# Layer 2 of a four-layer network: every token tile through the sorted expert slots, no routed expert dense

**Trace summary.** How to read it: one execution, slowest core, us unless ns; L and a number is a source line. 1 busy time by engine, 2 the same in 40 slices (tenths; PEclk the granted TensorE clock), 3 DMA queues, 4 the chain that set the end, 5 groups by cost and what they waited for, 6 DMA issues and landing times. The chain is left out here.

```text
span 1146.6 us, 23809 instructions
## 1 busy us (share of the span) xinstructions
PE 1048.1 (91%) x7372; PEld 757.9 (66%) x7372; DVE 886.3 (77%) x2332; ACT 599.1 (52%) x1266; POOL 629.8 (55%) x942
## 2 busy tenths in 40 slices
PE   7999987999998889999999998999999999999664
PEld 5666565566665679857777776778975777666513
DVE  3888847899998658677788887666767888878497
ACT  3555532566554325455555553234437777667476
POOL 2555545433254745278766767863407777786310
PEclk8999988899999889999999999999999999999865
DMA  7998020000000125500000000114500000000002
GB/s 199 374 399 338 1 84 1 2 2 2 4 28 24 36 73 153 153 19 22 19 20 21 25 19 26 32 56 109 153 1 21 22 20 22 19 13 1 1 0 74
DMA packets 71555, 74.16 MB, mean 65 GB/s; under 512 B 9866, under 2 KB 57492, under 8 KB 71316
## 3 DMA queue, kind: packets, MB, share of 16 engines
q1 hardware_dynamic: 65300, 60.13, 16.4%
q0 software_dynamic: 6144, 12.64, 3.8%
HBM read 26.97 MB, written 45.78 MB: 63 GB/s over the span
## 5 line engine op out<-in xcount | busy, mean ns | idle before, releaser
L1314 DVE TENSOR_REDUCE nmax<-S 128x16 f32<-128x1024 f32 (+1 forms) x128 | 139.4, 1089 | 75.1 <-PE S L2066 49.0
L812 POOL TENSOR_TENSOR arena<-arena,zinv 128x1024 f32<-128x1024 f32 (+1 forms) x96 | 155.0, 1615 | 63.1 <-DVE zinv L1408 62.5
L2066 PEld LDWEIGHTS OX<-arena,pT 128*128 128x128 f32 x1280 | 150.2, 191 | 45.7 <-issue 45.0
L2066 PE MATMUL OX<-arena,pT 128*128 128x128 f32 x1280 | 165.0, 280 | 6.1 <-ACT pT L1009 5.7
L1009 ACT ACTIVATE pT<-PT 128x512 f32<-128x512 f32 x224 | 123.5, 596 | 53.6 <-PE PT L2167 53.0
L1374 DVE TENSOR_TENSOR arena<-S,nmax 128x1024 f32<-128x1024 f32 (+1 forms) x128 | 136.0, 1062 | 0.2 <-issue 0.2
L2167 PE MATMUL PT<-ident,arena 128*128 128x128 f32 x896 | 123.8, 279 | 7.4 <-POOL arena L812 7.2
L1023 ACT ACTIVATE arena<-arena 128x1024 f32<-128x1024 f32 (+1 forms) x128 | 120.9, 945 | 14.3 <-DVE arena L1374 13.3
L2167 PEld LDWEIGHTS PT<-ident,arena 128*128 128x128 f32 x896 | 100.7, 142 | 38.9 <-POOL arena L812 29.3
L755 POOL TENSOR_TENSOR inverse<-moments,eps 128x2 f32<-128x2 f32 (+1 forms) x111 | 21.9, 197 | 185.7 <-DVE moments L1369 132.9
L763 POOL TENSOR_TENSOR inverse<-inverse,neg_half 128x2 f32<-128x2 f32 (+1 forms) x148 | 99.1, 669 | 11.8 <-POOL inverse L755 0.2
(11 more groups left out here) (387 smaller groups left out, 2442.8 us busy)
## 6 DMA issues: line engine op xcount, KB each, us to landing
x_sorted<-q_in SPq DMA_DIRECT2D x37, 387.0 KB, 5.0
y_sorted<-q_in SPq DMA_DIRECT2D x37, 384.0 KB, 4.8
arena<-x_sorted SPq DMA_DIRECT2D x62, 129.0 KB, 2.5
y_sorted<-arena SPq DMA_DIRECT2D x62, 128.0 KB, 2.1
x<-in_x SPq DMA_DIRECT2D x4, 512.0 KB, 7.9
out<-x SPq DMA_DIRECT2D x8, 256.0 KB, 2.3
moe_flat<-y_sorted,pos POOLq DMA_INDIRECT x96, 2.6
moe_flat<-in_L_gate_up_T SPq DMA_DIRECT2D x1, 1280.0 KB, 6.4
```

Of the source, the lines that this page charges most:

```text
L812: pool.tensor_tensor(pr, pr, z, ALU.mult).then_inc(s.probs_done, 1)
L1314: dve.tensor_reduce(nmax[:, p, 0:H], S[p][:, 0:W].rearrange("p (h k) -> p h k", h=H), AX.X, ALU.max, negate=True).then_inc(s.max_done, 1)
L2066: return pe.matmul(out, lhsT, rhs, start=start, stop=stop)
```

**Old kernel.**

| | before |
|---|---|
| median of 3 runs | 1149.65 us |
| profiled execution, its own time | 1148.79 us |
| span of the profile | 1146.6 us |
| mean granted TensorE clock | 0.953 |
| TensorE busy | 1048.1 us (91%) |
| VectorE busy | 886.3 us (77%) |
| ScalarE busy | 599.1 us (52%) |
| GpSimd busy | 629.8 us (55%) |

**Computes.**

```
scores = softmax(xt @ gate_w.T)
_, idx = top_k(scores + gate_bias, 2)
weights = take_along_axis(scores, idx, axis=1)
y = 0
for e in range(8):
    gate_e = sum(where(idx == e, weights, 0), axis=1)
    h = silu(xt @ w1[e].T) * (xt @ w3[e].T)
    y = y + gate_e[:, None] * (h @ w2[e].T)
z = silu(xt @ sw1.T) * (xt @ sw3.T) @ sw2.T
return y + z
```

**Modification.** In layer 2 all 32 tiles are sparse, with 39 slots in place of 31, and only the shared expert stays dense: 16 steps in place of 32. Twelve stand ahead of the slots (g 0 to 5) and four behind (g 7, then g 6). The fourth group of eight tiles is routed by VectorE behind the first shared steps (`LATE_ROUTING`), ranked at step 4, and the slots are counted at steps 5 to 7. GpSimd scatters groups 0 and 1 in the attention, four scatters to a step for four steps where it was two for eight, and groups 2 and 3 beside the shared steps. In layer 3 all tiles are gathered, eight steps ahead in place of two, and the three opening steps stand behind steps 1 to 3 of the last four. The buffers in memory grow to 288 x 128 rows and are filled at the start by 36 larger transfers each in place of 37. The token rows of tiles 24 to 31 use a buffer that held layer 2's raw weights.

```diff
-OPENING_EXPERT = {1: {4: -5, 5: -4, 6: -3}, 2: {4: -5, 6: -4, 8: -3}}
-FOLD_EXPERT = {0: 0, 2: 1, 4: 2, 6: 3}
-BIAS_EXPERT = 3
-
-SPARSE = 24
+OPENING_BEHIND = {1: {0: -5, 1: -4, 2: -3}, 2: {1: -5, 2: -4, 3: -3}}
+FOLD_BEHIND = {1: {0: 0, 2: 1, 4: 2, 6: 3}, 2: {0: 0, 1: 1, 2: 2, 3: 3}}
+BIAS_BEHIND = 3
+
 RG = 8
+ROTATED = 24
+SPARSE = {1: 24, 2: 32}
+SPARSE0 = {1: 0, 2: 24}
+RANKED = {1: 3, 2: 4}
+RANKED0 = {1: 0, 2: 3}
 SLOT = 2 * P
-CAP = SPARSE * P + SLOT
-SLOTS = 2 * SPARSE * P // SLOT + EXPERTS - 1
+CAP = SPARSE[2] * P + SLOT
+SLOTS = {l: 2 * SPARSE[l] * P // SLOT + EXPERTS - 1 for l in (1, 2)}
+SLOTS0 = {1: 0, 2: SLOTS[1]}
+SLOT_TABLE = 40
 ROW = D + 1
 X_RING, Y_RING = 10, 4
 KEYS1_RING = 8
...
+LATE_ROUTING = [[(0, 0), (0, 1)],
+                [(1, 2), (1, 3), (2, 0), (2, 1), (2, 2), (2, 3)],
+                [(3, 0), (3, 1), (3, 2), (3, 3), (4, 0), (4, 1)],
+                [(4, 2), (4, 3), (5, 0), (5, 1), (5, 2), (5, 3)],
+                [(6, 0), (6, 1), (6, 2), (6, 3), (7, 0), (7, 1)],
+                [(7, 2), (7, 3), (8, 0), (8, 1), (8, 2)]]
+LATE_RANK, LATE_COUNTS = 4, (5, 6, 7)
+GATHER_LEAD, ADD_LEAD, ADDED_AT = {2: 2, 3: 8}, {2: -1, 3: 5}, {2: RG, 3: 0}
...
-SORTED = EXPERTS * CAP + (EXPERTS - 1) * SLOT
-FILL_X, FILL_Y, FILLS = 774, 768, 37
+SORTED = 288 * P
+FILL_X, FILL_Y, FILLS = 1032, 1024, 36
...
+SHARED_ORDER = (0, 1, 2, 3, 4, 5, 7, 6)
+
+
 def dense_steps(l):
 
-    groups = [(6, range(8)), (7, range(8))] if l == 1 else [(g, (8, 9)) for g in range(6)] + [(6, range(10)), (7, range(10))]
+    groups = [(6, range(8)), (7, range(8))] if l == 1 else [(g, (8, 9)) for g in SHARED_ORDER]
     k, a, out = (0, 0, []) if l == 1 else (16, 16, [])
     for g, experts in groups:
...
-    return [d for d in DENSE[l] if (d.g == GROUPS - 1 and (l == 2 or d.e >= 4)) == last]
+    return [d for d in DENSE[l] if (d.g == 7 and d.e >= 4 if l == 1 else d.g >= 6) == last]
...
+                        if a.l == 2 and t == -2:
+                            last_rows_stored(1)
+                        if 0 <= t + GATHER_LEAD[a.l] < SPARSE[a.l - 1]:
+                            gather_first(a.l - 1, t + GATHER_LEAD[a.l])
+                    if a.l == 1 and t >= SCATTER_FROM[1]:
+                        scatter(1, (t - SCATTER_FROM[1]) // 8, (t - SCATTER_FROM[1]) % 8, (0,))
+                    late = (t - SCATTER_FROM[2]) % 8 if a.l == 2 and t >= SCATTER_FROM[2] else 8
+                    if late < 4:
+                        scatter(2, (t - SCATTER_FROM[2]) // 8, 2 * late)
...
-            pending = [(1, v) for v in range(LAST - SCATTER_FROM[2] - 8, 8)] + [(2, v) for v in range(8)]
-            for g in range(2, 8):
+            for g in range(2, 6):
+                scatter(2, 2, 2 * (g - 2))
                 pool.wait_ge(s.gu_done, k0[2] + 2 * (g - 1))
                 split_tokens(2, g)
-                if g < 6:
-                    scatter(2, *pending[g - 2])
-            for k, v in pending[4:]:
-                scatter(2, k, v)
+                scatter(2, 2, 2 * (g - 2) + 1)
+            for v in range(8):
+                scatter(2, 3, v)
+            pool.wait_ge(s.gu_done, k0[2] + 12)
+            split_tokens(2, 7)
             slots(2)
+            pool.wait_ge(s.slot_gu, SLOTS0[2] + SLOTS[2])
+            split_tokens(2, 6)
+            last_rows_stored(2)
+            for n in range(OPENING[0] + GATHER_LEAD[3]):
...
+                    if between and a.l == 3:
+                        between()
...
-                        if a.l in (2, 3) and t + 4 >= RG:
-                            dve.wait_ge(s.sparse_added, SPARSE * (a.l - 2) + t + 4 - RG + 1)
+                        if a.l in (2, 3) and t + 4 >= ADDED_AT[a.l]:
+                            dve.wait_ge(s.sparse_added, SPARSE0[a.l - 1] + t + 4 - ADDED_AT[a.l] + 1)
...
+                    n = t + ADD_LEAD[a.l] if a.l > 1 else -1
+                    adds = a.l in (2, 3) and 0 <= n < SPARSE[a.l - 1]
+                    if adds:
+                        xt, k = tokens(n + ADDED_AT[a.l]), SPARSE0[a.l - 1] + n + 1
+                        landed = 16 * (SPARSE0[a.l - 1] // 4 + n // 4 + 1)
...
+            def late_routing(stage):
...
+                    for i in range(2, 5):
+                        position(2, 2, i)
+                for at in LATE_ROUTING[stage]:
+                    routing2(3, at)
...
-                    last_routing2()
-                    slots_before()
+                    late_routing(0)
                 product(first[0])
                 for n, d in enumerate(first):
                     if n + 1 < len(first):
                         product(first[n + 1])
                     gather(d)
-                    if n == 0:
-                        slot_table()
-                    if l == 2 and n in (1, 3, 5, 7, 9):
-                        last_gates2((n - 1) // 2)
-                    if d.g == 6 and d.e == BIAS_EXPERT:
+                    if l == 1 and n == 0:
+                        slot_table(1)
+                    if l == 2 and n + 1 < len(LATE_ROUTING):
+                        late_routing(n + 1)
+                    if l == 2 and n in LATE_COUNTS:
+                        (count_slots, slots_before, slot_table)[n - LATE_COUNTS[0]](2)
+                    if n == BIAS_BEHIND:
...
-                    if d.g == 6 and d.e in FOLD_EXPERT:
-                        fold(ATTN[l + 1], FOLD_EXPERT[d.e])
-                    if n == 1:
+                    if n in FOLD_BEHIND[l]:
+                        fold(ATTN[l + 1], FOLD_BEHIND[l][n])
+                    if l == 2 and n == LATE_RANK:
+                        pe.wait_ge(s.m_evac, ATTN[l + 1].mn0 + 2)
+                        pe.wait_ge(s.n_evac, ATTN[l + 1].mn0 + 2)
+                        rank(2, 3)
+                    if l == 2 and n in LATE_COUNTS:
+                        count_slots(n - LATE_COUNTS[0])
+                    if n == (1 if l == 1 else len(first) - 1):
```

More of the change, by code:

```diff
@@ L377, in flamingo_program @@
         x = sb("x", [P, TILES, D])
-        xnT_wide = sb("xnT", [P, SPARSE + TILES * P])
-        xnT = xnT_wide[:, SPARSE:]
+        xnT_wide = sb("xnT", [P, SPARSE[1] + TILES * P])
+        xnT = xnT_wide[:, SPARSE[1]:]
         ctxT = sb("ctxT", [P, BATCHES * KEYS])
@@ L468, in flamingo_program, with rows_of @@
         base_row = sb("base_row", [1, RG, 8])
-        slot_row = sb("slot_row", [8, 32])
+        slot_row = sb("slot_row", [8, SLOT_TABLE])
         picked_bf = sb("picked_bf", [P, RG, 8], BF16)
[L471 to L478, removed]
+        seen = sb("seen", [P, 5, 8], BF16)
+        w_second = sb("w_second", [P, 4, RG])
+        slots_of = sb("slots_of", [8, 3, SLOT_TABLE])
+        slots_bf = sb("slots_bf", [8, SLOT_TABLE], BF16)
+        slot_f = sb("slot_f", [1, 4, SLOT_TABLE])
+        slot_expert = sb("slot_expert", [1, SLOT_TABLE], I32)
+        slot_start = sb("slot_start", [1, SLOT_TABLE], I32)
+        pos = {1: sb("pos1", [P, 2, SPARSE[1]], I32), 2: sb("pos2", [P, 2, SPARSE[2]], I32)}
         rk = rb[:, 16:24, :]
-        moe1_wide = sb("moe1", [P, SPARSE * ROW])
+        moe1_wide = sb("moe1", [P, 24 * ROW])
         moe1 = moe1_wide[:, 0:3 * 8 * P].rearrange("p (a e n) -> p a e n", a=3, e=8)
-        token_rows = {1: xnT_wide[:, 0:SPARSE * ROW].rearrange("p (t c) -> p t c", c=ROW),
-                2: moe1_wide[:, :].rearrange("p (t c) -> p t c", c=ROW)}
         moe2_flat = sb("moe2_flat", [P, 4864])
+        token_rows = {1: [xnT_wide[:, 0:24 * ROW].rearrange("p (t c) -> p t c", c=ROW)],
+                      2: [moe1_wide[:, :].rearrange("p (t c) -> p t c", c=ROW), moe2_flat[:, 0:RG * ROW].rearrange("p (t c) -> p t c", c=ROW)]}
+        def rows_of(l, n, count=1):
+            part = token_rows[l][n // 24]
+            return part[:, n % 24:n % 24 + count, :]
         moe2_in = moe2_flat[:, 0:3840].rearrange("p (a e n) -> p a e n", a=3, e=10)
@@ L739, in last_rows_stored @@
             def last_rows_stored(l):
-                for J in range(SLOTS * l - Y_RING, SLOTS * l):
+                for J in range(SLOTS0[l] + SLOTS[l] - Y_RING, SLOTS0[l] + SLOTS[l]):
                     pool.wait_ge(s.y_stored[J % Y_RING], 16 * (J // Y_RING + 1))
@@ L817, in step @@
                     if a.l in (2, 3):
-                        if 0 <= t + 2 < SPARSE:
-                            gather_second(a.l - 1, t + 2)
+                        if 0 <= t + GATHER_LEAD[a.l] < SPARSE[a.l - 1]:
+                            gather_second(a.l - 1, t + GATHER_LEAD[a.l])
                     if a.l == 1 and t in (32, 35):
                         split_tokens(1, 6 + t // 35)
-                    if a.l in (1, 2) and t >= SCATTER_FROM[a.l]:
-                        scatter(a.l, (t - SCATTER_FROM[a.l]) // 8, (t - SCATTER_FROM[a.l]) % 8, (1,))
+                    if a.l == 1 and t >= SCATTER_FROM[1]:
+                        scatter(1, (t - SCATTER_FROM[1]) // 8, (t - SCATTER_FROM[1]) % 8, (1,))
+                    if late < 4:
```

(69 more changed lines are left out.)

145 lines of the change are left out of this document (50 added, 95 removed).

**Forecast.** TensorE was taken as the bound around the change; -40 (dense steps) + 11 (slots) + 12 (hole) + 2 (packing) + 2 (layer 3 opening) + 2 (clock) = -11, so 1139 us from 1149.65, range 1127 to 1150.

**Effect.** The edit cost 2.4% of the run time.

The changed kernel takes 1175.89 us, the median of 4 runs (1174.38 to 1178.85), against 1150.02 us for the kernel before beside it: a ratio of 1.0244, 95% interval 1.0219 to 1.0269. It is slower by 26 us, where 11 us less was forecast. The profiled execution is the slowest of the four (1178.85 us) and spans 1177.1 us, with a mean granted TensorE clock of 0.929 (before 0.953), TensorE busy 1040.3 us and GpSimd 666.1 us (before 1048.1 and 629.8).

What follows compares the result with a forecast made beforehand.

Steps and rivals of the forecast that it cites:

- 12 us for the hole: Between shared steps and slots, TensorE was to stand idle about 12 us, where it had lost about one, because of GpSimd's scatters.
- 2 for the packing: In attention, scatters packed four to a step, with GpSimd already busy 20.14 of 24 us, were to cost about 2 us.
- the first slot at 772 us: After the last scatters end near 766, with 2.3 us landing, row loading and transposes, the first slot was to start near 772.
- 40 us of its work go and 11 come: On TensorE, 16 dense steps of 2.5 us removed save 40 us; 8 slots 1.38 us apart add 11 us.
- 0.996 us each: Price per indirect scatter on GpSimd, for the 32 scatters standing in its program between attention and slots.
- four groups at 5.5 and sixteen scatters: GpSimd's queue before the slots: four groups of four scatters and a split, about 5.5 us each, then sixteen, ending near 766.
- The strongest way to the slower side: Late last-group routing delays scatters some 10 us and layer 3's opening stands bare: together near 1154 us; slower given 0.09.
- About 2 more: Behind the slots, only four steps hide the last store, the gathers and layer 3's opening: about 2 us more.
- The hole may bring a similar dip: Behind TensorE's hole, a clock dip like the 0.93 seen in 700 to 724 was to cost 2 us.
- The larger fill at the start: At the kernel's start, the larger early fill was taken as hidden, adding no time.
- The eight more tiles of gathers: Gathers of eight more tiles were taken as hidden, adding no time.

**Why the prediction was wrong.**

**The main cause.** The change turned the stretch around the shared steps from one bound by TensorE into one bound by GpSimd's queue of scatters. With the scatters of the first two groups put back to two a step, and none for the last group, the kernel takes 1145.85 us in place of 1175.89: 30.0 us, more than the whole loss of 26. The first edit alone, with all work still done, takes 1169.57 us; the second alone 1156.87. With the sixteen of the third group (group 2) left out as well, it takes 1137.95 us. Where scatters are missing, work that the kernel needs is left out, so these runs show what the queue costs and are no better kernel. TensorE's arithmetic gain is real: 16 steps at 2.5 us against 8 slots at 1.38, and the 39 slots ran 12.2 us longer than the 31, where 11 were forecast.

**The step that failed.** The prediction had GpSimd's queue and the hole in front of the slots, but mis-sized both of its terms for them, 12 us for the hole and 2 for the packing. It put the first slot at 772 us, and it stood at 802.4; most of the miss of 37 us is in these 30. By the trace they come from three places:

| | forecast | measured | later by |
|---|---|---|---|
| first shared gate-up | 722 | 736.6 | 14.6 |
| from there to the end of the last scatter | 44 | 56.9 | 12.9 |
| landing, load, transposes, split, first slot | 6 | 8.9 | 2.9 |

**Point by point.**

- That TensorE bound this part of the kernel before, and that 40 us of its work go and 11 come, was right. That a hole would open in front of the slots because of the scatters was right in kind.
- "Scatters packed four to a step in attention ... cost about 2." At the first shared gate-up they cost 17.3 us, 736.6 in place of 719.3; with the first two groups spread again to two a step, and all else as changed, it stands at 720.2. The prediction named that GpSimd was busy 20.14 of 24 us there, and then priced the packing as if the rest of its time were spare. At the end of the attention a step is short: 5.2 us from one scaling to the next before, 7.8 at the same place with four scatters. Every scatter that did not fit pushed the scaling for which TensorE waits, and at last the first split. Already after group 0 the scaling had slipped from 682.1 to 687.9 us. Of the 17.3 us only 9.4 reached the first slot and 6.3 the time, for scatters that leave the attention stand behind it instead: 40 and not 32 between the first gate-up and the slots.
- "0.996 us each": this took the busy time of a scatter for its cost. One to the next is 1.27 us, as 0.30 us of issue precede each. For the 32 behind the attention that is 9 us more. A group of four scatters and a split came to 6.9 us (from one split at 735.98 to the next at 742.92, in the run with the first groups spread and the last group's scatters left out), not 5.5; TensorE has 5.1 us of work for it and paused 2.67 us there. Twice GpSimd also waited 1.4 us for the landing in the middle of a group, which was not counted. The prediction's own terms did not add up either: four groups at 5.5 and sixteen scatters from 722 end near 760, and it wrote 766. Those 6 us of slack made the miss smaller by chance.
- "So I expect a new hole of TensorE of about 12 us": it was 18.6 us, and it began at 779 and not at 760 us, for the late start, the half clock and a wait of 2.58 us for VectorE moved the shared steps. With the last sixteen scatters left out, the first slot stood at 781.5.
- The strongest way to the slower side, late routing on VectorE and a bare opening of layer 3, named the wrong engine for its first half: the table of slots was ready at 773.5 us, some 24 us before the rows. VectorE's late routing cost TensorE pauses (2.58 us in the changed kernel, 1.81 with the scatters out of the way), but not the hole.
- "About 2 more" for the opening behind four steps: six steps less should have taken 15 us off this stretch, and 5.1 came off, so the loss was 10 us. Without waiting for the first gathers the stretch fell from 23.7 to 20.2 us, and with the norms ahead of the shared product as well to 16.9.
- "The hole may bring a similar dip": it came more than once. The granted clock was 0.50 at 734 to 740, 0.55 over 782 to 800, 0.52 over 875 to 883 and 0.57 over 893 to 897 us, each in or behind a pause of TensorE. At the lower level the matmuls of 512 columns started 0.43 us apart and at the upper 0.23. The Trainium skill, "TensorE: Matmul & The Clock Gate", section "Wait — 56ns, not 53.3ns?", gives 426.7 ns at 1.2 GHz and about 215.7 ns at 2.4 GHz for 512 columns; the trace agrees with the first and is a little above the second.
- The larger fill at the start was rightly taken as hidden: the two traces reach layer 2 side by side (the scaling of 641.26 us before starts at 640.71 after).
- The eight more tiles of gathers, also taken as hidden, were not quite: about tiles 24 and 25 of layer 3, where the kernel before has none left to issue, TensorE paused 0.77 and 0.91 us for GpSimd's scaling, and the two tiles took 15.3 us in place of 13.6. No run left the gathers of these eight tiles out, so that they are the cause is read from the trace and not shown.

Of the 5.3 us lost behind the first scores of layer 3, these are about 2. The other 2.9 lie ahead of its fifth tile, at the half clock of 893 to 897 us; in the run with the first gathers left out and the norms ahead of the product, whose clock was 1.00 from 859 to 900 us, they were 0.4.

**What to carry to other kernels.**

Moving work to a path whose data goes through one engine's queue adds to that queue, and the queue's price per item is the distance from one start to the next, with the gap that precedes each, not the busy time. Before work is packed into the steps of a pipeline, look at the steps at its end, where a step is short and the same queue also feeds the critical engine. And when a gain is expected from taking filler work away, ask what the filler covered: here ten dense steps covered the scatters, and six more the store, the gathers and the norms of the next layer.

**What the runs showed of the hardware.**

- An indirect scatter of 128 rows keeps GpSimd 0.95 to 0.98 us within a row of them, and 0.30 us pass before the next, in every row of them seen here: the sixteen of the last group, with one landing between, took 21.5 us (772.0 to 793.5). The Trainium skill, "DMA: Bandwidth & Descriptors", section "Anatomy of one DMA — SWDGE (gpsimd) path", calls the time to generate descriptors small, so that many can be emitted before it shows. No run here splits the 1.27 us of a scatter into its parts; as a whole they made GpSimd the bottleneck of this kernel.
- The same page of the Trainium skill, section "Issuing engine by pattern", has indirect transfers issued by GpSimd. No run here tried another engine.
- Two parts of one serial queue, taken away together, moved the first slot by 31.9 us, where each alone moved it by 9.4 and 20.9: the gains add.
